# Attention scores of a pair in one group of TensorE work, and the experts' gate as two fp32r products

### Which function is being tuned?

```python
# x (8, 512, 128); 16 heads of 64; 4 experts of width 512, 4 rounds, top 2
h = layernorm(x) * (1 + ca) + sa
q, k, v = (einsum('bpm,hmd->bphd', h, W) + b for each of Q, K, V)
logits = where(causal, NEG_MASK, einsum('bqhd,bkhd->bhqk', q, k) / sqrt(64))
attn = einsum('bhqk,bkhd->bqhd', softmax(logits), v)
x = x + ga * (einsum('bqhd,hdm->bqm', attn, O_w) + O_b)
cur = layernorm(x) * (1 + cb) + sb
for r in range(4):
    flat = cur.reshape(-1, 128)
    vals, idx = top_k(flat @ Wg[r] + bg[r], 2)
    cw = sum(one_hot(idx, 4) * softmax(vals)[..., None], axis=1)
    hmid = gelu(einsum('nh,ehf->enf', flat, W1) + b1[:, None, :])
    y = einsum('enf,efh->enh', hmid, W2) + b2[:, None, :]
    cur = cur + einsum('ne,enh->nh', cw, y)
return x + gb * cur
```

### Which lines change?

In the attention TensorE now makes all four score tiles of the next pair in one group at the start of a step. Tile 1 lies in banks 5 and 6, tiles 2 and 0 share banks 0 and 1, and tile 3 lies in banks 2 and 3 (`PLACE`). The two halves of the transposes follow, with the q and k products between them, and the v products come after the output projection. Each tile has its own buffer for the negated scores, so VectorE's `minima` no longer waits for an earlier exponential. The orders of ScalarE and VectorE move with it.

The gate's weights are laid out once as 128 columns per round, in which each group of 32 columns holds the high parts of the four experts' weights, their low parts, and zeros. Per row and round the gate is then two fp32r products with these weights loaded and the tokens' high and low parts streaming, 512 columns each. Its logits come out with the experts on partitions; VectorE turns them with four 32 by 128 transposes, adds the two parts, and does the old steps spread over the unit that follows. GpSimd copies each round's gate weights into one fixed tile before it splits the new tokens. The table of weights is built between the first and second batch row by ScalarE and VectorE.

```diff
     ORDER = {
-        "pe": [("scores", 1), ("scores", 2), ("turn", 0), ("turn", 1), ("turn", 2), ("scores", 0), ("scores", 3),
-               ("turn", 3), ("turn", 4), ("turn", 5), ("items", 0), ("project", 0), ("rows", 0), ("values", 0)],
-        "act": [("scores", 1), ("turn", 0), ("scores", 2), ("scores", 0), ("scores", 3), ("turn", 3), ("items", 0),
-                ("values", 0)],
-        "dve": [("rows", 0), ("scores", 1), ("scores", 2), ("turn", 1), ("turn", 2), ("scores", 0), ("scores", 3),
-                ("turn", 4), ("inverse", 0), ("rows", 1), ("turn", 5), ("items", 0), ("rows", 2), ("inverse", 1)],
-        "pool": [("rows", 0), ("split", 0), ("inverse", 0), ("inverse", 1)],
+        "pe": [("scores", 1), ("scores", 2), ("scores", 0), ("scores", 3), ("turn", 0), ("turn", 1), ("turn", 2),
+               ("items", 0), ("turn", 3), ("turn", 4), ("turn", 5), ("rows", 1), ("project", 0), ("items", 1),
+               ("rows", 0), ("values", 0)],
+        "act": [("scores", 1), ("turn", 0), ("scores", 2), ("scores", 0), ("turn", 3), ("scores", 3), ("items", 0),
+                ("items", 1), ("rows", 0), ("values", 0)],
+        "dve": [("rows", 0), ("scores", 1), ("scores", 2), ("scores", 0), ("turn", 1), ("turn", 2), ("scores", 3),
+                ("inverse", 0), ("rows", 1), ("turn", 4), ("rows", 3), ("items", 0), ("turn", 5), ("inverse", 1),
+                ("rows", 2)],
+        "pool": [("rows", 0), ("split", 0), ("inverse", 0), ("inverse", 1), ("rows", 1)],
     }
     TILE_ORDER = (1, 2, 0, 3)
-    H_SLOT = 6
+    H_SLOT = 5
+    PLACE = {0: (0, 3 * P), 1: (5, 0), 2: (0, 0), 3: (2, 0)}
...
+        wg_all = sb(whole, "wg_all", [P, R, P], F32R)
+        wg_now = sb(whole, "wg_now", [P, P], F32R)
...
             prob = sb(ctx, "prob", [P, 4, P_COLS])
-            neg_s = [sb(ctx, f"neg_s{n}", [P, 2, (n + 1) * 256]) for n in range(2)]
+            neg_s = [sb(ctx, f"neg_s{i}", [P, 2, (i + 1) * P]) for i in range(TILES)]
...
-        def items(b, s):
-            return [(kind, index, b + rel) for kind, index, rel in ITEMS[s] if there(b + rel)]
+        def items(b, s, part):
+            return [(kind, index, b + rel) for kind, index, rel in ITEMS[s] if there(b + rel) and (kind == "v") == (part == 1)]
...
                 for g in range(TILES):
-                    sp.dma_start(cw_dram[k].rearrange("e (t g x) -> g t e x", g=TILES, x=32)[g],
+                    sp.dma_start(cw_dram[k].rearrange("e (g t x) -> g t e x", g=TILES, x=32)[g],
...
                     after(pe, dve_item["k"], nth("k", pair, row))
-                if i == 2:
+                    if there(b):
+                        after(pe, dve_pt, (b * PAIRS + s) * 4)
+                if i == 3:
...
                         after(pe, dve_item["h"], b + 2)
-                if i in (0, 3):
-                    after(pe, dve_min, tile_count(row, pair, i, 0) - 2)
                 tok, keys = slice(i * P, (i + 1) * P), slice(0, (i + 1) * P)
+                bank, col = PLACE[i]
                 for h in range(2):
                     half = slice(DH * h, DH * (h + 1))
-                    nc.tensor.matmul(ps[2 * (i // 2) + h][:, keys], q_sb[pair % 2][half, tok], k_sb[pair % 2][half, keys],
+                    nc.tensor.matmul(ps[bank + h][:, col:col + (i + 1) * P], q_sb[pair % 2][half, tok], k_sb[pair % 2][half, keys],
...
                     after(pe, act_pt, b * H + u)
-                else:
+                elif u % 2:
                     after(pe, dve_pt, (b * H + u - 1) * 2 + c)
+                elif there(scored(b, u // 2)[0]):
+                    after(pe, dve_min, tile_count(*scored(b, u // 2), 1, c - 1) + 1)
...
                     if part == "items":
-                        for what in items(b, s):
+                        for what in items(b, s, i):
                             item(b, s, *what)
                     if part == "project" and there(projected(b, s)[0]):
                         project(*projected(b, s))
-                    if part == "rows" and s == 4 and there(b - 1):
+                    if (part, i, s) == ("rows", 0, 4) and there(b - 1):
                         bank_read(3, b, s)
                         turn_normal("h2", b - 1, ps[3])
-                    if part == "rows" and s == 5 and there(b + 1):
+                    if (part, i, s) == ("rows", 1, 5) and there(b + 1):
...
                 if isinstance(q, int) and q == 0 and k == 0:
-                    pe.wait_ge(act_cur, 1)
+                    pe.wait_ge(dve_clo, 1)
                 else:
                     pe.wait_ge(pool_clo, q * ROWS + k)
-                for t in range(TILES):
-                    last = nc.tensor.matmul(ps[6][:, t * E:(t + 1) * E], cur[k][:, t * P:(t + 1) * P],
-                                            wg_sb[:, bass.ds(r * E, E)], start=True, stop=True)
-                last.then_inc(pe_gate, 1)
+                pe.wait_ge(pool_wg, q + 2)
+                after(pe, dve_gate, (q * ROWS + k - 1) * GATE + 1)
+                nc.tensor.matmul(ps[6][:, :], wg_now[:, :], cur_hi[k][:, :], start=True, stop=False)
+                nc.tensor.matmul(ps[6][:, :], wg_now[:, :], cur_lo[k][:, :], start=False, stop=True).then_inc(pe_gate, 1)
...
                         act.wait_ge(dve_wlo if pair == 0 else pool_wlo, h + 1)
-                    nc.scalar.activation(prob[:, head % 4, w], neg_s[i // 2][:, h, 0:(i + 1) * P], ACT.Exp, scale=-1.0,
+                    nc.scalar.activation(prob[:, head % 4, w], neg_s[i][:, h, :], ACT.Exp, scale=-1.0,
...
                         exps(*scored(b, s), i)
-                        if s == H_SLOT and i == TILE_ORDER[0] and there(b + 1):
-                            normed(b + 1)
+                    if part == "rows" and s == H_SLOT and there(b + 1):
+                        normed(b + 1)
                     if part == "turn" and there(b):
                         turned(b, 2 * s + i // 3)
                     if part == "values" and there(weighted(b, s)[0]):
                         attended(*weighted(b, s))
                     if part == "items":
-                        for what in items(b, s):
+                        for what in items(b, s, i):
...
                 step(0, s)
+            act.wait_ge(ld_ffn, 16 * (3 + TILES))
+            act.wait_ge(pool_wg, 1)
+            by_row = wg_sb[:, :].rearrange("p (r e) -> p r e", e=E)
+            wide = wg_all[:, :, :].rearrange("p r (a x) -> p r a x", x=32)
+            for a in range(TILES):
+                last = nc.scalar.copy(wide[:, :, a, 0:E], by_row)
+            last.then_inc(act_wg, 1)
...
             def gate_tanh(n, q):
-                act.wait_ge(dve_gate, (q * ROWS + n // E) * GATE + 10)
+                act.wait_ge(dve_gate, (q * ROWS + n // E) * GATE + 12)
...
                     high(n, q, 0)
+                    if n % E == 1:
+                        gate_tanh(n, q)
                     gelu(n, q, 2)
                     high(n, q, 1)
                     gelu(n, q, 3)
-                    if n % E == 0:
-                        gate_tanh(n, q)
...
                 w = (i + 1) * P
+                bank, col = PLACE[i]
                 for h in range(2):
-                    after(dve, act_exp, tile_count(b, pair, i, h) - 3)
-                    after(dve, pe_s, tile_count(b, pair, i, h) + 1)
+                    after(dve, pe_s, tile_count(b, pair, 0 if i == 2 else i, h) + 1)
                     dve.sem_inc(dve_waited, 1)
-                    nc.vector.tensor_tensor_reduce(neg_s[i // 2][:, h, 0:w], ps[2 * (i // 2) + h][:, 0:w], mask[:, S - w:S],
+                    nc.vector.tensor_tensor_reduce(neg_s[i][:, h, :], ps[bank + h][:, col:col + w], mask[:, S - w:S],
...
                     modulate2(b - 1, ps[3])
-                if (s, i) == (5, 2) and there(b + 1):
+                if (s, i) == (5, 3) and there(b + 1):
...
                 step(0, s)
+            dve.wait_ge(act_wg, 1)
+            by_row = wg_sb[:, :].rearrange("p (r e) -> p r e", e=E)
+            wide = wg_all[:, :, :].rearrange("p r (a x) -> p r a x", x=32)
+            for a in range(TILES):
+                last = nc.vector.tensor_tensor(wide[:, :, a, E:2 * E], by_row, wide[:, :, a, 0:E].bitcast(F32), ALU.subtract)
+            last.then_inc(dve_wg, 1)
...
-            def gates(k, r, q):
+            def gates(k, r, q, part):
                 base = (q * ROWS + k) * GATE
                 by_j = logit[:, :, :].unsqueeze(2).to_broadcast([P, TILES, E, E])
                 by_e = logit[:, :, :].unsqueeze(3).to_broadcast([P, TILES, E, E])
-                dve.wait_ge(pe_gate, q * ROWS + k + 1)
-                nc.vector.tensor_tensor(logit[:, :, :], ps[6][:, 0:TILES * E].rearrange("p (t e) -> p t e", e=E),
-                                        bg_sb[:, bass.ds(r, 1), :, :].rearrange("p r t e -> p (r t) e"), ALU.add).then_inc(dve_gate, 1)
-                dve.wait_ge(dve_gate, base + 1)
...
+                if part == 0:
```

(89 more changed lines are left out.)

### What does the profiler show before the change?

How to read it: one execution, slowest core, us unless ns; L and a number is a source line. 1 busy time by engine, 2 the same in 40 slices (tenths; PEclk the granted TensorE clock), 3 DMA queues, 4 the chain that set the end, 5 groups by cost and what they waited for, 6 DMA issues and landing times.

```text
span 1460.2 us, 27925 instructions
## 1 busy us (share of the span) xinstructions
PE 1410.8 (97%) x7566; PEld 1050.8 (72%) x7566; DVE 1014.8 (69%) x2770; ACT 1057.2 (72%) x2428; POOL 650.8 (45%) x875
## 2 busy tenths in 40 slices
PE   6999999999999999998899999999999999999997
PEld 4666666666666666665688887788878888788886
DVE  5767677676676758574677676667766676777766
ACT  5767676767676767674777877777777778778785
POOL 4566656665656565655432323232323323233232
PEclk9999999999999999999899999999999999999999
DMA  7000000000000000000010111111121101111011
GB/s 185 3 1 2 2 1 0 1 0 1 0 0 1 0 1 0 0 1 1 29 59 29 58 33 64 38 58 49 38 65 37 58 29 58 37 65 58 30 58 44
DMA packets 37923, 43.60 MB, mean 30 GB/s; under 512 B 13717, under 2 KB 19402, under 8 KB 37834
## 3 DMA queue, kind: packets, MB, share of 16 engines
q1 hardware_dynamic: 37690, 42.29, 9.2%
q10 hardware_dynamic: 144, 0.39, 0.1%
HBM read 40.31 MB, written 2.36 MB: 29 GB/s over the span
## 4 chain that ended last, share of the span: by engine, by line
PE 80%; issue 8%; DVE 4%; POOL 4%; ACT 2%; SPq 0%; DMA 0%; DVEq 0%; POOLq 0%; ACTq 0%
PE bank L489 10%; PE bank L458 10%; PE bank L474 9%; PE bank L591 7%; PE bank L576 7%; PE bank L578 6%; PE bank L577 6%; PE bank L593 6%; PE bank L592 6%; PE bank L405 4%; PE bank L403 4%; PE bank L404 4%; POOL cur L1138 2%; POOL prob L1074 1%; PE bank L561 1%
## 5 line engine op out<-in xcount | busy, mean ns | idle before, releaser
L959 DVE TENSOR_TENSOR hid_lo<-bank,hid_hi 128x512 fp32r<-128x512 f32 x512 | 340.3, 687 | 200.6 <-ACT hid_hi L727 192.5
L722 ACT ACTIVATE bank<-bank,biasT 128x512 f32<-128x512 f32 x512 | 342.6, 669 | 168.7 <-PE bank L578 165.9
L1138 POOL TENSOR_TENSOR cur<-cur,share 128x512 f32<-128x512 f32 x128 | 165.3, 1291 | 505.8 <-DVE share L967 505.7
L1074 POOL TENSOR_SCALAR prob<-prob,rinv 128x256 f32<-128x256 f32 (+3 forms) x512 | 263.5, 538 | 204.4 <-DVE rinv L806 203.7
L793 DVE CUSTOM_DVE_ANT_0 neg_s<-bank,mask 128x256 f32<-128x256 f32 (+3 forms) x512 | 231.2, 488 | 170.6 <-PE bank L458 133.2
L673 ACT ACTIVATE prob<-neg_s,negmax 128x256 f32<-128x256 f32 (+3 forms) x512 | 282.5, 554 | 40.0 <-DVE negmax L793 40.0
L727 ACT CAST hid_hi<-bank 128x512 fp32r<-128x512 f32 x512 | 294.5, 612 | 0.0
L576 PE MATMUL bank<-cur_hi,w_hi 128*128 128x512 f32 x512 | 203.4, 397 | 9.5 <-DVE hid_lo L959 7.7
L489 PEld LDWEIGHTS bank<-ident,prob 128*128 128x128 f32 x1280 | 137.7, 141 | 94.4 <-issue 63.7
L591 PE MATMUL bank<-hid_hi,w_hi 128*128 128x512 f32 x512 | 203.6, 398 | 1.3 <-DVE share L967 1.3
L577 PE MATMUL bank<-cur_lo,w_hi 128*128 128x512 f32 x512 | 202.0, 394 | 0.0
(11 more groups left out here) (124 smaller groups left out, 1936.8 us busy)
## 6 DMA issues: line engine op xcount, KB each, us to landing
cwb<-expert_weights SPq DMA_DIRECT2D x128, 256.0 KB, 3.8
expert_weights<-cwT SPq DMA_DIRECT2D x128, 2.0 KB
out_x<-x_sb SPq DMA_DIRECT2D x8, 256.0 KB, 2.3
w_raw<-in_L_ffn_W SPq DMA_DIRECT2D x1, 1024.0 KB, 12.4
prob<-in_L_attn_Q_w SPq DMA_DIRECT2D x1, 512.0 KB, 5.9
prob<-in_L_attn_K_w SPq DMA_DIRECT2D x1, 512.0 KB, 7.3
prob<-in_L_attn_V_w SPq DMA_DIRECT2D x1, 512.0 KB, 4.2
prob<-in_L_attn_O_w SPq DMA_DIRECT2D x1, 512.0 KB, 5.8
```

Of the source, the lines that this page charges most:

```text
L722: nc.scalar.activation(ps[c][:, :], ps[c][:, :], ACT.Gelu_apprx_tanh, bias=biasT[:, b1:b1 + 1]).then_inc(act_hid, 1)
L959: nc.vector.tensor_tensor(hid_lo[n % 2][:, c, :], ps[c][:, :], hid_hi[n % 2][:, c, :].bitcast(F32), ALU.subtract).then_inc(dve_lo, 1)
```

### How long did it take before?

| | |
|---|---|
| time, median of 3 runs | 1463.4 us (1462.62 to 1464.44) |
| the profiled execution | 1461.95 us, span 1460.2 us |
| TensorE (PE) busy | 1410.8 us, 97% |
| ScalarE (ACT) busy | 1057.2 us, 72% |
| VectorE (DVE) busy | 1014.8 us, 69% |
| GpSimd (POOL) busy | 650.8 us, 45% |
| mean granted TensorE clock | 0.991 |

### What was expected?

The prediction took TensorE to bound both parts of the kernel. Gains of 14.5 us (gate), 10 us (score group) and 6 us (waits), summed as 30 us, less 4 us allowance, gave 1437 us, between 1421 and 1456.

### What happened to the run time?

Faster: a run takes 3.0% less time than it did.

The changed kernel takes 1419.7 us (median of 4 runs, 1417.83 to 1421.35) beside 1463.9 us of the kernel before. The ratio is 0.9699 with a 95% interval of 0.9682 to 0.9716: 3.0% faster, just outside the lower end of the forecast range (1421 us).

What follows compares the result with a forecast made beforehand.

Steps and rivals of the forecast that it cites:

- The direction and the bottleneck: Whole kernel: TensorE bounds both parts, busy for 97% of the span; chance 0.86 for faster, 0.04 same, 0.10 slower.
- one score group less: Attention: saves some 0.35 us per step, net 0.15 us after the added type change, some 10 us over 64 steps.
- the cost of splitting the transposes: Attention: q and k products between the transposes add one change from fp32 to fp32r and back, about 0.2 us.
- The price of one score group: Attention, TensorE: entering a score group costs about 0.18 us, leaving it about as much by estimate; some 0.35 us per step.
- The waits for GpSimd: Attention: with transposes after all scores, most of TensorE's 8.6 us of waits for the normalised probabilities go, say 6 us.
- The gate term: Experts' gate: two streaming fp32r products cost 0.46 us instead of 0.91 us, 14.5 us less over 32 gates.
- The allowance of 4 us for setup and new waits: Whole kernel: 4 us taken off the summed gain for small new waits and the extra setup.
- The strongest way to the other side: Attention: ScalarE delivers q too late for the next step's scores; 0.5 us per step, 32 us, about 1474 us; slower 0.10.

### Why was the prediction wrong, and where it was right?

**The direction and the bottleneck were right.** TensorE's own sequence sets the time, and the change paid in what it took from that sequence. The forecast was 1437 us; measured were 1419.7 us, a ratio of 0.9699 (0.9682 to 0.9716).

**The main cause is the attention, at twice the forecast size.** The prediction allowed 10 us for one score group less and 6 us for the waits that would go. With the attention's half of the change alone the kernel took 1432.3 us beside 1462.2 us, a gain of 30 us. A plain step of the attention (one pair of heads, nothing else in it) went from 10.15 to 9.79 us. From start to start, two score groups of 1.28 and 1.32 us became one of 2.36, and the two halves of the transposes, which took 1.24 and 1.06 us, take 1.06 and 1.01 us. That is 0.47 us less per step, of which some 0.1 us came back because one more fp32r product now stands right behind fp32 work. Putting one score tile back behind the first transposes raised a plain step to 10.19 us and the kernel to 1442.4 us.

**The failed step is the cost of splitting the transposes.** The q and k products now stand between the two halves of the transposes, and the prediction priced that at 0.2 us per step, as a change to fp32r and back. At this place only the way from fp32 to fp32r costs anything, 0.09 us, and the ten transposes behind the fp32r products take 0.05 us less than they took behind the scores (1.01 us for 1.06), so the split costs some 0.04 us. Over 64 steps the difference is 10 of the 14 us that the attention gave beyond its forecast. The price of one score group makes about 3 more: 0.35 us in the prediction, and 0.40 us in the kernel with one score tile put back. With these two figures the net per step is 0.36 us, as measured, and not 0.15. The split is also what makes the gain possible. With all twenty transposes in one piece and the q and k products behind them, a plain step took 10.12 us and the kernel 1437.7 us, mostly because the fourth chunk then waits until the first has left its bank: the load for it starts at 417.54 us, right after the copy out of that bank has ended at 417.49.

**The waits for GpSimd went as forecast.** They were 1.2 us in one step of each batch row; that step went from 11.12 to 9.53 us, and so fell by 1.2 us more than a plain one did. The forecast was 6 us in all, and the six batch rows of the steady part give 7.

**The gate term had the right size for the wrong reason.** The prediction gave 14.5 us for 32 gates. The gate did fall from 0.91 to 0.47 us as two fp32r products, 13.6 us over the 31 gates behind the first, and from the first gate to the end the trace is 15.0 us shorter. But behind this sum stand two more terms of about the same size that the prediction did not have. Two units behind the gate TensorE now comes to the low parts that VectorE makes before they are ready (its weight loads stand idle for them for 16.9 us in all), so that the distance between two gates fell from 22.71 only to about 22.6 us where 22.27 was due. And three such distances became shorter in which VectorE had held TensorE up with all its gate steps in one piece: 27.8 to 23.6 us in the first, 26.5 to 22.8 us in two at an edge of the outer loop, some 12 us. What was given back is then 13.6 + 11.6 - 15.0, some 10 us. With the steps put back at one place and the two products kept, the kernel took 1435.6 us, some 15 us more. That is a ratio of 0.9803 (0.9780 to 0.9827), where the attention's half without any of the gate change has 0.9789 (0.9772 to 0.9805), and from the first gate to the end both traces take 765.3 us. So the new gate, with the four transposes and the addition that it asks of VectorE, brought nothing that could be measured until its steps were spread. No run spreads the steps of the old gate, so how the gain divides between the products and the spreading stays open. In time, the experts' half alone gained only 9 us (1453.3 beside 1462.2 us).

**The allowance of 4 us for setup and new waits** was of the right kind: the first gate now waits 3.7 us for the copy of its weights instead of 1.4 us for the tokens, and the stretch from the last step to that gate grew by 3.7 us. It was offset by a start of the attention 3.2 us earlier, whose cause stays open; among the eight kernels the first of the 60 steps started between 42.1 and 48.9 us. The forecast missed by 17 us. The attention's size makes 14 of them by the time of its half alone, and the allowance, nearly all offset, about 3.

**The strongest way to the other side did not come.** It was that ScalarE would deliver q too late for the next scores, at 0.5 us in each step. ScalarE's q came late once, for 1.3 us, between 30 and 648 us. The 1474 us given for this case does not come out of the two terms named beside it: 1463.4 + 32 - 14.5 is 1481 us.

**What stays open:** what takes back the 10 us. Moving VectorE's last three gate steps ahead of the weighting of the expert's output gave 1423.5 us and won nothing. TensorE's wait moved from the low parts to the weighted output (19.3 us of idle weight loads in 32 places), and the slowing beside GpSimd's addition moved from the last gate step (1086 to 174 ns) to the step that makes the experts' weights (159 to 890 ns). A kernel with less gate work on VectorE in that unit, or with no VectorE step of two SBUF inputs beside GpSimd's addition, was not tried.

### What carries over to other kernels?

Count the changes of shape in TensorE's sequence and price one from start-to-start distances on both sides: the products ahead of the change, and the group itself. Here one group of 64-row products more cost 0.40 us per step. What stands between two users of the same PSUM banks is not idle filler: before calling a reordering a cost, see which copy it covers. And where an engine off the critical path does a burst of small steps, ask when it reaches the next loop edge; here putting such a burst back cost 15 us, as much as the whole change of the gate had brought in the trace.

### What did the runs show of the hardware?

- A VectorE step with two SBUF inputs can be held up by GpSimd's addition. The last gate step (128x16) took 1.16 us from 819.82, beside an addition on GpSimd from 819.66 to 820.95, and 0.17 us where GpSimd stood still. This is the pair in the changed kernel, VectorE and then GpSimd:

```profile
819.62 0.17 DVE L986 TENSOR_REDUCE pair_sum<-picked 128x4 f32<-128x16 f32 x1
819.82 1.16 DVE L989 SCALAR_TENSOR_TENSOR gap<-pair_sum,logit 128x16 f32<-128x16 f32 x1
```
```profile
819.66 1.29 POOL L1193 TENSOR_TENSOR cur<-cur,share 128x512 f32<-128x512 f32 x1 [5.70 <-DVE share L1011]
```

  The reduction ahead of it has one input and ran at full speed beside the same addition. With the step moved ahead of the addition, another VectorE step with two SBUF inputs (`cw<-th,chosen`, 128x16) came to stand beside it and took 0.97 us instead of 0.16. The Trainium skill, "GPSIMD Engine Reference", section Specifications, says that the two engines share their SBUF interfaces and contend where a VectorE instruction has two SBUF inputs; the trace agrees.
- With all gate steps in one piece ahead of the edge of the outer loop, VectorE starts nothing for 3.08 us there (3.06 us in the kernel with the new gate's steps at one place). With only the transposes ahead of the edge it stands idle for 1.30 us, until ScalarE is ready, and TensorE does not wait. Whether the 3 us are always there and partly hidden, or depend on the code, no run shows.
- After a stop of TensorE of 2 us in the kernel before, the granted clock was 0.57 in the 4 us from 945 us on, which is the level of 1.2 GHz for most of them and 2.4 GHz for the rest, and at the lower level products came 0.43 us apart instead of 0.23. The distance between gates that holds this stop is 3.8 us longer than the others, 2.0 of it the stop and nearly all of the rest the clock.
- The first fp32r product behind fp32 transposes took 0.32 us to the next start instead of 0.23, and fp32 transposes behind fp32r products cost nothing. The last fp32r product ahead of the `values` products (fp32, 64 columns of weights) took 0.33 us, in both kernels.
